# Attention score matmuls on alternate 64-row halves, with six score banks split four for the maxima and two for the exponentials

### What does this kernel compute?

```python
q = x @ Wq.T + bq; k = x @ Wk.T + bk; v = x @ Wv.T + bv
qm = q.reshape(d_batch * NB_HEADS, q_len, d_head)      # 64 x 1024 x 8
km = k.reshape(d_batch * NB_HEADS, q_len, d_head)
vm = v.reshape(d_batch * NB_HEADS, q_len, d_head)
att = jnp.einsum('nqd,nkd->nqk', qm, km)
att = jax.nn.softmax(att, axis=-1)
...
att_out = jnp.einsum('nqk,nkd->nqd', att + batch_pos, vm)
...
```

### Which lines change?

Each head's q and k parts take 48 partitions (51 with the rows of the maximum) instead of 96 (128): only the part products (0 with 0, 1, 2), (1 with 0, 1) and (2 with 0) are kept. Heads 0 and 1 of four lie on partitions 0 and up, heads 2 and 3 on partitions 64 and up, so `scores_t` of a head and `scores` of the head two later use different halves. `ps_s` becomes two pairs of banks, `ps_st` two banks. One DVE instruction takes the negated maximum over both banks of a pair; the second reduction per head is gone. The clearing of `qa` and `ka` goes; the rows of ones come by DMA.

```diff
-PROWS = 96
-MROW = 96
+TERMS = ((0, 3, 0), (1, 2, 3), (2, 1, 5))
+PROWS = 6 * DH
+MROWS = PROWS + NPART
+HALF = 64
-RING = 3
+RING = 2
+WIDE = 8
...
-        qa = sc.sb("qa", [P, 4, PW], BF16)
-        ka = sc.sb("ka", [P, 4, PW], BF16)
+        qa = sc.sb("qa", [P, 2, PW], BF16)
+        ka = sc.sb("ka", [P, 2, PW], BF16)
...
-        ps_s = sc.ps("ps_s", [P, RING, 512])
+        ps_s = sc.ps("ps_s", [P, 2, 2, 512])
...
+        def rows_of(b, count, first=0):
+
+            return slice(HALF * (b // 2) + first, HALF * (b // 2) + first + count)
...
-            def tile_max(m, b, u):
-                dve.wait_ge(s_done, CH * m + u + 1)
-                dve.tensor_reduce(qmax[:, b % 2, u // 2, u % 2:u % 2 + 1], ps_s[:, slot(b, u), :], AX_X, ALU.max
-                                  ).then_inc(max_done, 1)
-
-            def head_max(m, b):
-
-                dve.wait_ge(max_done, CH * (m + 1))
-                at_least(dve, mp_steps, 4 * (m - 1))
-                dve.tensor_reduce(nmax[:, b % 2, :], qmax[:, b % 2], AX_X, ALU.max, negate=True
-                                  ).then_inc(nmax_done, 1)
+            def tile_max(m, b, t):
+
+                dve.wait_ge(s_done, CH * m + 2 * t + 2)
+                if t == 0:
+                    at_least(dve, mp_steps, 4 * (m - 1))
+                dve.tensor_reduce(nmax[:, b % 2, t:t + 1], ps_s[:, t % 2].rearrange("q c x -> q (c x)"), AX_X, ALU.max,
+                                  negate=True).then_inc(max_done, 1)
...
             def scores(m, b, u):
 
-                at_least(pe, max_done, slot_free(m, b, u))
-                pe.matmul(ps_s[:, slot(b, u), :], qa[0:PROWS, b, ds(u // 2, P)], ka[0:PROWS, b, ds(u % 2, 512)],
+                if u % 2 == 0:
+                    at_least(pe, max_done, WIDE * m + u // 2 - (1 if b % 4 + u > 0 else 0))
+                pe.matmul(ps_s[:, u // 2 % 2, u % 2, :], qa[rows_of(b, PROWS), b % 2, ds(u // 2, P)],
+                          ka[rows_of(b, PROWS), b % 2, ds(u % 2, 512)],
                           start=True, stop=True).then_inc(s_done, 1)
...
             def scores_t(n, b, j):
 
                 at_least(pe, exp_done, slot_free(n, b, j))
-                pe.matmul(ps_st[:, slot(b, j), :], ka[:, b, ds(j // 2, P)], qa[:, b, ds(j % 2, 512)],
+                pe.matmul(ps_st[:, slot(b, j), :], ka[rows_of(b, MROWS), b % 2, ds(j // 2, P)],
+                          qa[rows_of(b, MROWS), b % 2, ds(j % 2, 512)],
                           start=True, stop=True).then_inc(st_done, 1)
```

More of the change, by code:

```diff
@@ L525, in attention_stage @@
         sc = Scope(nc, ctx, "at")
-        qa = sc.sb("qa", [P, 4, PW], BF16)
-        ka = sc.sb("ka", [P, 4, PW], BF16)
+        qa = sc.sb("qa", [P, 2, PW], BF16)
+        ka = sc.sb("ka", [P, 2, PW], BF16)
         va = sc.sb("va", [P, 4, KT * (DH + 1)])
         probs = sc.sb("probs", [P, KT // 2, 2, PW])
-        qmax = sc.sb("qmax", [P, 2, KT, 2])
         nmax = sc.sb("nmax", [P, 2, KT])
@@ L542, in attention_stage @@
         ps_st = sc.ps("ps_st", [P, RING, 512])
-        ps_s = sc.ps("ps_s", [P, RING, 512])
+        ps_s = sc.ps("ps_s", [P, 2, 2, 512])
         ps_o = sc.ps("ps_o", [P, 512])
         ps_tok = sc.ps("ps_tok", [P, 512])
-        set_done = sc.sem("set_done")
+        ones_in = sc.sem("ones_in")
         zeros_set = sc.sem("zeros_set")
@@ L556, in attention_stage @@
         max_done = sc.sem("max_done")
-        nmax_done = sc.sem("nmax_done")
         mp_steps = sc.sem("mp_steps")
@@ L587, in load_qk @@
             def load_qk(h, b):
[L588 to L595, removed]
+                for a, n, first in TERMS:
+                    to = rows_of(b, n * DH, first * DH)
+                    q_rows = s["q"][ds(h, 1)][:, a].rearrange("o (d g) r -> o d (g r)", d=DH)
+                    sp.dma_start(qa[to, b % 2, :], q_rows.to_broadcast([n, DH, PW]) if n > 1 else
+                                 q_rows.rearrange("o d x -> (o d) x")).then_inc(qk_in[b], 16)
+                    k_rows = s["k"][ds(h, 1)][:, 0:n].rearrange("o a (d g) r -> (o a) d (g r)", d=DH)
+                    sp.dma_start(ka[to, b % 2, :], k_rows if n > 1 else
+                                 k_rows.rearrange("a d x -> (a d) x")).then_inc(qk_in[b], 16)
             def load_v(h, b):
@@ L604, in max_rows @@
                 for a in range(NPART):
-                    sp.dma_start(qa[MROW + a:MROW + a + 1, b, :].rearrange("o (t x) -> o t x", t=KT),
+                    sp.dma_start(qa[rows_of(b, 1, PROWS + a), b % 2, :].rearrange("o (t x) -> o t x", t=KT),
                                  mT[ds(a, KT), b % 2, :]).then_inc(max_in[b], 16)
-            sp.wait_ge(set_done, 2)
             for h in range(3):
@@ L611, in _ @@
                 load_v(h, h)
+                if h == 0:
+                    for b in range(4):
+                        sp.dma_start(ka[rows_of(b, NPART, PROWS), b % 2, :], w["ones"]).then_inc(ones_in, 16)
             max_rows(0, 0, 0)
@@ L652, in max_parts @@
                 at_least(pool, mT_mm, n - 1)
-                pool.wait_ge(nmax_done, n + 1)
+                pool.wait_ge(max_done, WIDE * (n + 1))
                 pool.tensor_tensor(mparts[:, b, 0, :], nmax[:, b, :], zeros[:, :], ALU.add).then_inc(mp_steps, 1)
@@ L735, in _ @@
             for m in range(2):
-                for u in range(CH):
-                    tile_max(m, m, u)
-                head_max(m, m)
+                for t in range(KT):
+                    tile_max(m, m, t)
             def step(n, i, p):
@@ L742, in step @@
                 ahead = not static or n + 2 < HEADS
-                for u in range(CH):
+                for t in range(KT):
                     if ahead:
-                        tile_max(n + 2, p + 2, u)
-                    if u == 2 and p % 2 == 1 and (not static or n > 1):
+                        tile_max(n + 2, p + 2, t)
+                    if t == 1 and p % 2 == 1 and (not static or n > 1):
                         token_out(pair_of(i, p - 1), i - 1 if p == 1 else i, (p // 2 + 1) % 2)
-                if ahead:
-                    head_max(n + 2, p + 2)
             rounds(dve, HEADS, 4, step)
@@ L798, in tokens @@
                     last.then_inc(tok_mm, 1)
-            pe.wait_ge(set_done, 3)
+            pe.wait_ge(ones_in, 64)
             pe.wait_ge(ps_o_set, 1)
@@ L1757, in _layouts @@
         "sel": _selector(),
+        "ones": np.ones((NPART, PW), mybir.dt.np(BF16)),
         "reverse": np.eye(P, dtype=np.float32)[::-1].copy(),
```

### What does the profiler show before the change?

The page is one execution under the profiler, slowest core; times in us unless marked ns, Lnnn a source line. Parts: engine busy times, 40 slices in busy tenths (PEclk is TensorE's granted clock), DMA queues, the critical chain, the costliest instruction groups (busy, mean ns, idle before and its releaser), DMA issues. The chain is left out here.

```text
span 2414.6 us, 36647 instructions
## 1 busy us (share of the span) xinstructions
PE 2028.1 (84%) x9480; PEld 1201.7 (50%) x9480; DVE 1877.6 (78%) x3046; ACT 1403.6 (58%) x2516; POOL 628.6 (26%) x643
## 2 busy tenths in 40 slices
PE   6697999999999999955529999999442349999999
PEld 3596233333333333324417777777221327777776
DVE  6202888888888888827449999999499549999998
ACT  3100577777777777731137887788221138877887
POOL 3200000000000000003105555555044014555554
PEclk8798899999999999975559999999776559999999
DMA  7741111111111111122250223320301260322210
GB/s 144 160 107 45 31 34 33 33 29 33 33 32 33 33 32 30 28 52 87 89 151 20 49 59 62 64 55 10 117 24 35 80 165 11 62 63 63 48 45 14
DMA packets 202719, 138.66 MB, mean 57 GB/s; under 512 B 91954, under 2 KB 166468, under 8 KB 202564
## 3 DMA queue, kind: packets, MB, share of 16 engines
q1 hardware_dynamic: 180976, 124.44, 21.7%
q10 hardware_dynamic: 19716, 6.74, 1.3%
q0 software_dynamic: 1920, 6.29, 0.7%
HBM read 107.00 MB, written 30.02 MB: 57 GB/s over the span
## 5 line engine op out<-in xcount | busy, mean ns | idle before, releaser
L711 DVE TENSOR_REDUCE at_qmax<-at_ps_s 128x1 f32<-128x512 f32 x1024 | 635.3, 683 | 111.4 <-PE at_ps_s L759 110.9
L684 ACT ACTIVATE at_probs<-at_ps_st 128x512 f32<-128x512 f32 x1024 | 557.2, 601 | 217.0 <-PE at_ps_st L773 217.0
L1325 POOL TENSOR_TENSOR f_hl<-f_hs,f_hh 128x512 fp32r<-128x512 f32 x288 | 441.2, 1533 | 478.6 <-ACT f_hh L1351 478.6
L1412 DVE TENSOR_TENSOR f_hs<-f_h,f_gb 128x512 f32<-128x512 f32 x512 | 485.7, 978 | 28.3 <-ACT f_h L1357 23.2
L1357 ACT ACTIVATE f_h<-f_psH,f_bfc 128x512 f32<-128x512 f32 x576 | 397.7, 690 | 156.3 <-PE f_psH L1443 153.8
L759 PE MATMUL at_ps_s<-at_ka,at_qa 96*128 96x512 bf16 x1024 | 396.9, 389 | 16.6 <-DMA at_ka<-s_k 13.9
L773 PE MATMUL at_ps_st<-at_qa,at_ka 128*128 128x512 bf16 x1024 | 389.2, 382 | 1.4 <-ACT at_probs L684 1.3
L1351 ACT CAST f_hh<-f_hs 128x512 fp32r<-128x512 f32 x576 | 352.4, 613 | 13.6 <-DVE f_hs L1412 13.6
L1401 DVE TENSOR_TENSOR f_hl<-f_hs,f_hh 128x512 fp32r<-128x512 f32 x288 | 315.6, 1096 | 0.0
L1441 PE MATMUL f_psH<-f_fh,f_wh 128*128 128x512 f32 x576 | 235.0, 408 | 57.2 <-DVE f_wl L1382 29.4
L782 PE MATMUL at_ps_o<-at_probs,at_va 128*9 128x512 f32 x2048 | 267.8, 594 | 2.4 <-ACT at_oT L693 1.3
(11 more groups left out here) (195 smaller groups left out, 2146.1 us busy)
## 6 DMA issues: line engine op xcount, KB each, us to landing
f_gb<-s_gT SPq DMA_DIRECT2D x128, 256.0 KB, 8.9
at_qa<-s_q SPq DMA_DIRECT2D x192, 48.0 KB
at_ka<-s_k SPq DMA_DIRECT2D x192, 48.0 KB
rb_window<-s_table SPq DMA_DIRECT2D x16, 515.5 KB, 4.0
s_fT<-n_fT SPq DMA_DIRECT2D x24, 256.0 KB, 2.1
f_wraw<-in_Wfc SPq DMA_DIRECT2D x8, 576.0 KB, 11.0
f_wraw<-in_Wproj SPq DMA_DIRECT2D x8, 576.0 KB, 10.4
f_f<-s_fT SPq DMA_DIRECT2D x16, 256.0 KB, 6.6
```

The costliest lines, as they stand in the source:

```text
L684: act.activation(probs[:, pair, j // 2 % 2, ds(j % 2, 512)], ps_st[:, slot(p, j), :], ACT.Exp).then_inc(exp_done, 1)
L711: dve.tensor_reduce(qmax[:, b % 2, u // 2, u % 2:u % 2 + 1], ps_s[:, slot(b, u), :], AX_X, ALU.max).then_inc(max_done, 1)
L1325: pool.tensor_tensor(hl[:, u % SR], hs[:, u % SR], hh[:, u % SR].bitcast(F32), ALU.subtract).then_inc(hl_odd, 1)
L1412: dve.tensor_tensor(hs[:, u % SR], h[:, u % HR], gb[:, p, u // HM], ALU.mult).then_inc(hs_done, 1)
```

### How long did it take before?

| | |
|---|---|
| time, median of 3 | 2413.01 us (2412.32 to 2413.72) |
| profiled execution, span | 2414.6 us |
| PE busy | 2028.1 us (84%) |
| DVE busy | 1877.6 us (78%) |
| ACT busy | 1403.6 us (58%) |
| row maxima L711, DVE, x1024 | 635.3 us, 683 ns each; idle before 111.4 us, for PE |
| exponentials L684, ACT, x1024 | 557.2 us, 601 ns each; idle before 217.0 us, for PE |
| scores L759, PE, x1024 | 389 ns each |
| transposed scores L773, PE, x1024 | 382 ns each |
| copy of the head's outputs L693, ACT | 592 ns each, once per head |

### Faster or slower?

Slower: a run takes 0.66% more time than it did.

| | before | after |
|---|---|---|
| time, median | 2413.11 us | 2428.07 us (2425.71 to 2433.59) |
| profiled execution, span | 2414.6 us | 2428.4 us |
| first / last copy of the turned maxima (64 of them, one per head) | 248.6 / 1030.7 us | 244.9 / 1036.8 us |
| last exponential begins | 1046.4 us | 1060.1 us |

The changed kernel is slower by 0.66%: the ratio is 1.0066, with a 95% interval from 1.0052 to 1.008. The starts in the table split up the 13.8 us between the two profiled executions. A copy of the turned maxima follows once per head, so the distance between copies is the time of a head. The attention gets going 3.7 us earlier. From the first copy to the last, 63 heads take 791.9 us instead of 782.1, that is 12.57 us per head instead of 12.41: 9.8 us more. From the last copy to the last exponential it is 23.3 us instead of 15.7: 7.6 us more.

The account below looks back on a forecast made before the run. TensorE's issue order was taken to bound the attention, with waits for two exponential banks: 12.5 us per head against 12.44, plus 0.1 for small waits. 64 x 0.15 - 2 = +7 us; forecast 2419 us, between 2386 and 2464.

Parts of the forecast that it names:

- The limit per head: Attention: third transposed matmul waits for the first exponential, block 2.98 us, 11.9 us per head; 12.5 with copy and tokens.
- small waits: Attention, per head: waits that could not be placed, guessed to add 0.1 us.
- the halves run together: TensorE score matmuls: two on different 64-row halves cost 0.22 us instead of 0.44, removing up to 0.88 us per block.
- The lighter VectorE: Maxima: eight reductions of some 1.15 us, none per head at the end; not the limit, so only the prologue gains.
- The start: Before the attention: VectorE's shorter prologue saves some 2 us.
- The tokens: Token matmuls in the attention use all rows and break the pairing: an estimated 0.4 us per head.
- the end of the attention: Last heads of the attention: the prediction gave no separate term for them.
- a lower clock: Attention, TensorE idle in each block: costs about the same as halves not overlapping, 2450 to 2500 us; no separate chance.
- a faster kernel: Whole kernel: chance 0.36; strongest way, freed maxima banks and pairing hide tokens and copies, 12.1 us per head, about 2391 us.

### Why was the prediction right in the main, and where it was short?

**The main cause.** The change joins a gain and a loss, and the loss is larger. Running each head's score matmuls in pairs on two halves of the array takes time away: with three banks for the exponentials and three for the maxima it brought 2413.3 us to 2399.9, although the attention's start gave some 4 us of that and the clock at its end, of which more below, took back some. Giving the exponentials two banks instead of three costs time: without pairs it brought 2413.3 us to 2459.2, and with pairs it is the step from 2399.9 to 2428.1 us. A block of four exponentials is then set by a round trip and not by TensorE's work: the first two transposed matmuls fill both banks in 0.22 us, the third waits until the first exponential is done and starts 1.15 us into the block, and the block takes 2.86 to 2.94 us, where the old one without waits took 2.83. With three banks and pairs it is the fourth that waits, and the block took 2.52 us.

**The limit per head.** It was forecast that the transposed matmuls would wait for the exponentials and that a block would be 2.98 us; undisturbed ones are 2.86 and 2.94. A head without tokens was forecast at about 12.05 us; with seven of eight left out it measured 12.10. With 0.1 us for small waits, which was a guess, the sum was 0.15 us more per head than before; measured are 12.57 against 12.41 us, 0.16 more. That step holds, and so does the assumption that the halves run together. That the figures agree to 0.01 us is in part luck: the block was taken as somewhat too long, and that the block with the turning of the maxima takes 3.19 us was not in the sum.

**The lighter VectorE.** The prediction gave nothing for it but a shorter start, and that is right. With four banks but maxima over 512 columns, the changed kernel took 2429.7 us, the same as with maxima over 1024: 512 instructions of 1223 ns against 1024 of about 686 ns, on an engine that was waiting for scores in any case.

**The start.** Forecast 2 us less, measured 3.7 us less. VectorE's clearing of the two operand arrays (two instructions of 1.76 us and one of 3.47 us) is gone from before the first maximum, but the first score matmul starts only 3.6 us earlier (233.0 us instead of 236.6), because it now waits for the rows of ones: TensorE's idle time before it ends with their DMA. Kernels with the same loads had their first copy of the turned maxima at 242.1, 244.6 and 244.9 us, so the gain is not exact to better than some 3 us.

**The tokens.** The prediction added an estimated 0.4 us per head because they break the pairing. They do, at 0.65 us from pair to pair, but taking seven of eight out saved 0.47 us per head in the changed kernel and 0.47 us in the kernel before. So the time per head gives no sign that they became dearer, and they don't explain the difference.

**What was missing.** The forecast excess was 6 us (2419 against 2413; the terms as written, 64 times 0.15 less 2, give between 7 and 8) and the measured one 15. Between the two traces the heads make 9.8 us and the start takes 3.7, which is about the forecast. The term that the prediction put at nothing is the end of the attention: 7.6 us more from the last copy of the turned maxima (there is one such copy per head) to the last exponential. The last two heads have no head ahead, so TensorE has no score matmuls to put beside the transposed ones. In the kernel before, the granted clock still stayed at 1.00 while the last transposed scores ran; in the changed one it fell to 0.5 with the whole last head to go, and a block went from 2.86 to 4.15 us. With score matmuls that nobody reads issued beside those two heads the clock stayed up and the kernel took 2421.4 us: 7 us less, of which 4.5 are seen at that end. The other 3.1 us stand there at full clock. The prediction named a lower clock only as a rare case for the whole stage, where it didn't occur: it was 1.00 from 300 to 1000 us. The fall comes with the pairs: with pairs and three banks for each of the two uses the clock fell too and the end took 21.8 us, and with the bank split alone it stayed up and the end took 17.8 us, against 15.7 in the kernel before.

**How much the hit says.** The range was 78 us wide, more than five times the measured change, and the prediction gave 0.36 to a faster kernel. The forecast of the whole is worth less than its terms, of which the one for the heads is borne out.

**What stays open.** Of the 3.1 us at the end at full clock (18.8 us with the added matmuls against 15.7), 2.1 appeared also with the bank split alone, so they can be put down to the two banks; the last 1.0 us is not explained. That the added matmuls cost nothing themselves was not tried. Why the clock falls in one kernel and not in the other is not shown either. In the 13 us before the fall TensorE was busy for 11.67 us with 66 matmuls. From 1030 to 1043 us too, it was busy for 12.17 us with 81 matmuls in the kernel with the added ones, and for 11.32 us with 75 in the kernel before; both kept their clock until the last exponential.

### What carries over to other kernels?

When two matmuls are made to run together, count what the engine behind them needs: with a ring of two banks and a producer that waits in order, the third result can't start before a whole round trip is over (here matmul to start of the exponential 0.50 us, exponential 0.60 us, release 0.05 us), and issuing the matmuls closer together doesn't shorten it. With three banks the same wait fell on the fourth. Price each part of a joint change alone; here the pairs with three banks for each use gained 0.5%, the bank split without pairs lost 1.9%, and together they lost 0.7%. And look at the clock where a pipeline runs empty: with pairs it fell there before the attention was over, and a block of 2.86 us became one of 4.15.

### What did the runs show of the hardware?

Matmuls of 48 and 51 rows on partitions 0 and up and 64 and up start within 0.01 us of each other where neither had to wait, and each takes hardly longer than one of 96 or 128 rows alone (384 and 385 ns against 381 ns): the pairing is complete, not partial. I had not expected that adding 32 matmuls that nobody reads, issued beside others on the other half, would be worth 7 us. Nor that the clock would tell apart kernels whose TensorE looks about equally busy beforehand: 11.67 of 13 us before the fall, 11.32 of 13 us in the kernel that kept it. Nor that a reduction over 1024 columns of two banks, 1223 ns, would be so little better than two over one bank: pairs of them in a row took 2.35 to 2.57 us, while four of 512 columns took 2.48 us.
